# Twelve stack loads moved from SyncE's queue to ScalarE's, with all operations reordered

## The edit

The two blocks of six loads leave SyncE's program, where each was issued as four loads and then two. In ScalarE's program each load has a step of its own in a new table, `LOAD_AT`; the first of six waits as before for the stack and for the high part, the fifth for the low part. All other steps are new as well; the operations themselves, their shapes and their waits stay.

```diff
-    "rope_QA": 679, ... "split_q": 832, "split_q_lo": 1043, "load_q": 869, "rope_add_k": 1135, "split_k": 1134,
-    "split_k_lo": 1138, "load_k": 1437,
+    "rope_QA": 710, ... "split_q": 807, "split_q_lo": 861, "rope_add_k": 915, "split_k": 1089, "split_k_lo": 1215,
...
+LOAD_AT = [[821, 1009, 1019, 1059, 1061, 1085], [1237, 1251, 1340, 1341, 1369, 1376]]
...
 # SyncE
-            def load_terms(stack, part, terms, loaded):
-                for term in terms:
-                    for ab in range(2):
-                        sp.dma_start(rows_of(stack, 2 * term + ab, 0, SLOTS), parts[:, part, ab, :].bitcast(F32)).then_inc(loaded, 16)
...
-                        if (n := batch_at(AT[name], b, s)) is not None:
-                            own = stack[parity_at(AT[name], par)]
-                            sp.wait_ge(exp_full, past(EXPS * NG * (n - 1)))
-                            sp.wait_ge(qk_hi, 2 * n + i + 1)
-                            load_terms(own, 0, hi_terms, loaded)
-                            sp.wait_ge(qk_lo, 2 * n + i + 1)
-                            load_terms(own, 1, lo_terms, loaded)
...
 # ScalarE, behind the two splits
+                    for i, (stack, terms, loaded) in enumerate(((q_stack, (0, 2, 1), q_loaded), (k_stack, (0, 1, 2), k_loaded))):
+                        for j, t in enumerate(LOAD_AT[i]):
+                            if (n := batch_at(t, b, s)) is not None:
+                                if j == 0:
+                                    act.wait_ge(exp_full, past(EXPS * NG * (n - 1)))
+                                    act.wait_ge(qk_hi, 2 * n + i + 1)
+                                if j == 4:
+                                    act.wait_ge(qk_lo, 2 * n + i + 1)
+                                nc.scalar.dma_start(rows_of(stack[parity_at(t, par)], 2 * terms[j // 2] + j % 2, 0, SLOTS),
+                                                    parts[:, j // 4, j % 2, :].bitcast(F32)).then_inc(loaded, 16)
```

More of the change, by code:

```diff
@@ L42 @@
 AT = {
[3 rows of a table removed]
-    "rope_QA": 679, "rope_QB": 812, "rope_KA": 953, "rope_KB": 1033, "rope_add_q": 1032, "split_q": 832,
-    "split_q_lo": 1043, "load_q": 869, "rope_add_k": 1135, "split_k": 1134, "split_k_lo": 1138, "load_k": 1437,
[4 rows of a table removed]
-    "gather0": 2648, "gather1": 3046, "recip": 3098, "spread": 3209, "spread_read": 3431, "normalize": 3193,
-    "attn_hi": 3301, "attn_lo": 3228, "O0": 3386, "O0+": 3430, "O1": 3432, "O1+": 3433, "read_O0": 3398,
-    "read_O1": 3480, "store": 3707,
[3 rows of a table added]
+    "rope_QA": 710, "rope_QB": 712, "rope_KA": 842, "rope_KB": 859, "rope_add_q": 789, "split_q": 807,
+    "split_q_lo": 861, "rope_add_k": 915, "split_k": 1089, "split_k_lo": 1215, "V0": 818, "V0+": 899, "V1": 845,
[4 rows of a table added]
+    "recip": 2922, "spread": 3259, "spread_read": 3445, "normalize": 3198, "attn_hi": 3298, "attn_lo": 3200, "O0": 3274,
+    "O0+": 3277, "O1": 3284, "O1+": 3304, "read_O0": 3327, "read_O1": 3492, "store": 3662,
 }
 MAX_AT = [
[4 rows of a table removed]
[4 rows of a table added]
 ]
 TURN_AT = [
[4 rows of a table removed]
-]
[L69 to L72, removed]
[4 rows of a table added]
+]
+M_AT = [[1768], [2024], [2202], [2420]]
+HIGH_AT = [[1785], [2086], [2341], [2643]]
+LOW_AT = [[1737], [1977], [2234], [2628]]
+SEND_AT = [[1932, 2007], [2402, 2487], [2493, 2547], [2734, 2898]]
+LOAD_AT = [[821, 1009, 1019, 1059, 1061, 1085], [1237, 1251, 1340, 1341, 1369, 1376]]
 EXP_PE_AT = [
[4 rows of a table removed]
[4 rows of a table added]
 ]
 EXP_AT = [
[4 rows of a table removed]
-]
[L85 to L88, removed]
[4 rows of a table added]
+]
+MASK_AT = [[1938, 1972, 2089, 2175], [2231, 2270, 2362, 2375], [2384, 2561, 2594, 2612], [2627, 2733, 2850, 2851]]
+AV_AT = [[2075, 2076, 2141, 2146], [2269, 2338, 2373, 2404], [2465, 2650, 2671, 2687], [2818, 2840, 2912, 2940]]
+COPY_AT = [[2368], [2624], [2788], [3060]]
+GROUP_TABLES = (MAX_AT, TURN_AT, M_AT, HIGH_AT, LOW_AT, SEND_AT, LOAD_AT, EXP_PE_AT, EXP_AT, MASK_AT, AV_AT, COPY_AT)
 STEPS = sorted({t % SPAN for t in list(AT.values()) + [t for table in GROUP_TABLES for row in table for t in row]})
@@ L264, in exp_view, with rows_of @@
             return bank.rearrange("p (h t) -> p h t", h=2)
+        def rows_of(stack, r, slot, slots):
+            return stack[r:P:8, slot:slot + slots, :].rearrange("r h t -> r (h t)").bitcast(F32)
         block = ctx.enter_context(nc.Block())
@@ L281, in _ @@
                     sp.dma_start(bv_rows[LANE * q:LANE * q + LANE, e:e + 1], part.unsqueeze(1)).then_inc(c_in, 16)
-            def rows_of(stack, r, slot, slots):
-                return stack[r:P:8, slot:slot + slots, :].rearrange("r h t -> r (h t)").bitcast(F32)
             def lane_rows(stack, r, slot, slots):
                 return stack[r:P:LANE, slot:slot + slots, :].rearrange("r h t -> r (h t)").bitcast(F32)
-            def load_terms(stack, part, terms, loaded):
-                for term in terms:
-                    for ab in range(2):
-                        sp.dma_start(rows_of(stack, 2 * term + ab, 0, SLOTS), parts[:, part, ab, :].bitcast(F32)).then_inc(loaded, 16)
             def batch(b, par):
@@ L299, in batch @@
                         sp.dma_start(x_in[:, :, :], x_tiles[n]).then_inc(x_loaded, 16)
-                    for i, (name, stack, hi_terms, lo_terms, loaded) in enumerate((("load_q", q_stack, (0, 2), (1,), q_loaded),
-                                                                                   ("load_k", k_stack, (0, 1), (2,), k_loaded))):
-                        if (n := batch_at(AT[name], b, s)) is not None:
-                            own = stack[parity_at(AT[name], par)]
-                            sp.wait_ge(exp_full, past(EXPS * NG * (n - 1)))
-                            sp.wait_ge(qk_hi, 2 * n + i + 1)
-                            load_terms(own, 0, hi_terms, loaded)
-                            sp.wait_ge(qk_lo, 2 * n + i + 1)
-                            load_terms(own, 1, lo_terms, loaded)
                     for g in range(NG):
```

## The program it belongs to

```python
xn = layernorm(x)
Q, K, V = xn @ Wq.T + bq, xn @ Wk.T + bk, xn @ Wv.T + bv   # split into 16 heads of 16
Q, K = rope(Q), rope(K)
w = softmax(where(causal, Q @ K.T / sqrt(16), -1e9))
attn = (w @ V) @ Wo.T + bo
xp = xn shifted by one token (zeros first)
r = sigmoid((mu_r * xn + (1 - mu_r) * xp) @ W_r.T)
k = square(relu((mu_k * xn + (1 - mu_k) * xp) @ W_k.T))
out = x + attn + r * (k @ W_v.T)
```

## Where the time went without the edit

| | |
|---|---|
| median of three runs | 2006.15 us (1999.75 to 2007.65) |
| profiled execution | 2013.5 us, span 2011.8 us |
| TensorE matmul / weight load busy | 95% / 64% |
| DVE, ScalarE, GpSimd busy | 70%, 58%, 54% |
| an exponential of 512 columns on ScalarE, mean | 599 ns |
| DMA share of 16 engines, mean granted clock of TensorE | 42.3%, 0.976 |

### Its profile

The page is one execution under the profiler, slowest core; times in us unless marked ns, Lnnn a source line. Parts: engine busy times, 40 slices in busy tenths (PEclk is TensorE's granted clock), DMA queues, the critical chain, the costliest instruction groups (busy, mean ns, idle before and its releaser), DMA issues.

```text
span 2011.8 us, 40468 instructions
## 1 busy us (share of the span) xinstructions
PE 1903.3 (95%) x13956; PEld 1286.6 (64%) x13956; DVE 1411.7 (70%) x5046; ACT 1159.2 (58%) x2346; POOL 1092.9 (54%) x977
## 2 busy tenths in 40 slices
PE   1799999999999999999999999999999999999984
PEld 1566666666666666666666666676666666666652
DVE  5476777777777777777777777777777776777760
ACT  1265565666656665566566665556666655665652
POOL 3355555555664555655555565455565645555631
PEclk9899999999999999999999999999999999999987
DMA  2335443434444344544443454434454434344411
GB/s 63 85 81 112 110 109 89 103 86 109 109 109 108 84 101 89 119 103 109 97 98 90 101 119 104 108 76 98 93 119 103 109 91 101 86 109 106 106 46 44
DMA packets 139026, 195.05 MB, mean 97 GB/s; under 512 B 26920, under 2 KB 80296, under 8 KB 138824
## 3 DMA queue, kind: packets, MB, share of 16 engines
q1 hardware_dynamic: 138824, 192.47, 42.3%
HBM read 52.83 MB, written 18.87 MB: 36 GB/s over the span
## 4 chain that ended last, share of the span: by engine, by line
PE 63%; DMA 13%; DVE 7%; ACT 6%; SPq 4%; POOL 4%; issue 4%; POOLq 0%; ACTq 0%; DVEq 0%
PE unit_ps L379 25%; PE av_ps L454 11%; PE exp_ps L440 10%; PE unit_ps L370 8%; PE max_ps L424 8%; DMA rec<-rscratch 7%; POOL num L735 3%; DMA rscratch<-sums 3%; DMA sums<-av_sb 2%; ACT p_first L509 2%; ACT xa_hi L536 2%; DVE max_ps L589 2%; SPq L323 2%; DVE rot L625 1%; DVE tmp L625 1%
## 5 line engine op out<-in xcount | busy, mean ns | idle before, releaser
L589 DVE CUSTOM_DVE_ANT_0 max_ps<-max_ps,causal 128x128 f32<-128x128 f32 (+3 forms) x2048 | 956.6, 515 | 341.3 <-PE max_ps L424 334.9
L440 PE MATMUL exp_ps<-q_stack,k_stack 64*128 64x256 f32 (+2 forms) x2048 | 541.6, 372 | 23.4 <-ACT p_second L509 13.5
L424 PE MATMUL max_ps<-k_stack,q_stack 62*128 62x256 f32 (+2 forms) x2048 | 537.4, 372 | 5.7 <-issue 3.4
L509 ACT ACTIVATE p_first<-exp_ps 128x512 f32<-128x512 f32 x512 | 285.7, 599 | 236.8 <-PE exp_ps L440 231.4
L440 PEld LDWEIGHTS exp_ps<-q_stack,k_stack 64*128 64x128 f32 x2048 | 297.5, 186 | 193.1 <-ACT p_first L509 49.2
L424 PEld LDWEIGHTS max_ps<-k_stack,q_stack 62*128 62x128 f32 x2048 | 293.4, 187 | 183.7 <-issue 87.4
L509 ACT ACTIVATE p_second<-exp_ps 128x384 f32<-128x384 f32 x512 | 229.9, 489 | 194.3 <-PE exp_ps L440 190.7
L589 DVE DVE_READ_ACCUMULATOR2_ANT mx<- 128x1 f32 x2048 | 286.6, 140 | 0.0
L695 POOL TENSOR_SCALAR_AFFINE_SELECT p_first<-p_first 128x512 f32<-128x512 f32 x128 | 81.4, 636 | 353.9 <-ACT p_first L509 353.9
L509 ACT ACTIVATE p_third<-exp_ps 128x512 f32<-128x512 f32 x256 | 144.2, 591 | 81.1 <-PE exp_ps L440 80.9
L712 POOL TENSOR_TENSOR parts<-rot,parts 128x1024 fp32r<-128x1024 f32 x64 | 152.5, 2382 | 58.7 <-ACT parts L548 58.7
(11 more groups left out here) (137 smaller groups left out, 4487.1 us busy)
## 6 DMA issues: line engine op xcount, KB each, us to landing
q_stack<-parts SPq DMA_DIRECT2D x192, 256.0 KB, 5.0
k_stack<-parts SPq DMA_DIRECT2D x192, 256.0 KB, 6.9
x_in<-in_x SPq DMA_DIRECT2D x32, 512.0 KB, 3.8
y<-in_x SPq DMA_DIRECT2D x32, 512.0 KB, 3.9
num<-av_sb SPq DMA_DIRECT2D x256, 64.0 KB
rec<-rscratch SPq DMA_DIRECT2D x32, 512.0 KB, 4.8
out_x<-y SPq DMA_DIRECT2D x32, 512.0 KB, 2.9
q_stack<-negm_hi SPq DMA_DIRECT2D x128, 8.0 KB
```

Source lines behind the costliest of these rows:

```text
L424: last = nc.tensor.matmul(max_ps[:, t % MAX_BANKS, 2 * P * a:2 * P * a + keys], q_stack[par][rows, slot, P * qt:P * qt + P], k_stack[par][ ...
L440: last = nc.tensor.matmul(exp_view(u)[:, h, :], k_stack[par][rows, slot, P * kt:P * kt + P], q_stack[par][rows, slot, q0:S], start=True, s ...
L509: nc.scalar.activation(p_of[kt][:, h0:h0 + heads, :], view, ACT.Exp, scale=DK ** -0.5).then_inc(exp_done, 1)
L589: last = nc.vector.tensor_tensor_reduce(out=max_ps[:, t % MAX_BANKS, col:col + keys], in0=max_ps[:, t % MAX_BANKS, col:col + keys], in1=ca ...
```

## Timing with the edit

New time over old: 0.993, so faster.

| | kernel before | changed kernel | ratio, 95% interval |
|---|---|---|---|
| median, first chip (10 and 10 runs) | 2005.97 us | 1992.59 us | 0.993, 0.991 to 0.9949 |
| median, another chip (17 and 6 runs) | 1999.4 us | 1984.68 us | 0.9923, 0.9896 to 0.995 |
| profiled execution, first chip | 2013.5 us | 1991.24 us | |

A forecast was written before the change was run, and what follows sets the result against it. The prediction took TensorE to set the time, busy for 1903.3 of 2011.8 us. From 2006 us it took off 30 for late weight loads and added 16 for a new ScalarE wait: about 1992 us, range 1955 to 2040.

The forecast's parts named there:

- TensorE's own work sets the time: Whole kernel: TensorE is busy for 1903.3 of 2011.8 us, so another order can win mostly inside that busy time.
- weight loads that came late: TensorE's score matmuls of 256 columns: 304 and 311 ns against 281, estimated 54 us of late weights; 30 us won.
- loads spread and moved to another queue: Twelve loads a batch go from SyncE to ScalarE, ending runs of four 256 KB transfers; ScalarE has idle time for 384 issues.
- the new wait of ScalarE's split of the keys for the queries' loads: ScalarE, one exponential behind the last query load: 2 to 4 us a batch, 0.5 us exposed, 16 us in all.
- The strongest way to the other side: Two exponential banks let TensorE cover little: 1.2 us per stall shows in 32 batches, order wins nothing, 2045 us; slower 0.33.

## Review

### Why the prediction was right, and where its sum was not

The forecast was 1992 us, 0.7% faster; measured were 1992.59 us. The direction and the size came out, but most of the sum's terms were not what moved: a gain of 30 us that did not come where it was looked for stood against a cost of 16 us whose size is not settled. That the two met within 1 us of the measured time is luck.

**What made it faster.** The main cause is the new order of TensorE's own work: the stretches in which it multiplies over all 128 rows of its array ("full-row") take 39.49 us a batch for 40.04, 17.6 us over 32 batches, where 13.4 us were won on the first chip and 14.7 on another. The new order goes 25 times a batch, not 27 times, from full-row matmuls to the score matmuls over half the rows and back. With two such changes put into the changed kernel, and neither the loads nor other steps touched, it took 2014.5 us instead of 1984.7 on the same chip, at the same clock. Of these 29.8 us, 0.41 us a batch or 13 us lie in the full-row stretches, about as much as the whole gain. The rest lies in the score stretches, for the most part because each of the two changes leaves a single score matmul alone, which the kernel before never does; so 29.8 us is too high a price for its two changes. The Trainium skill, "TensorEngine Tiling (Array Packing)", Key Properties, says that a change of the tiling mode drains TensorE. The trace agrees: 0.21 us for a lone transposition that takes 0.03 us inside a full-row stretch.

That changes of kind cost time is shown by this; that their smaller number alone made the kernel faster is not. With one change fewer the old order took 2007.3 us for 1999.4, because what was saved came back as waits. In the kernel before and in three versions of it, one with that change fewer, one with a wait taken away and one with the loads issued by ScalarE, a batch took 58.7 to 58.8 us once the time lost to the clock is taken out; the changed kernel took 58.1 to 58.2. What holds the old order at that pace is open, and the forecast's premise that TensorE's own work sets the time is not borne out there. The saving needs the times of its loads as well: with the new order kept and the loads issued by SyncE at other times, the full-row stretches stayed at 39.44 us, but other waits made the kernel 1.1% slower than the kernel before.

**The granted clock.** Before, ScalarE's copy of the normalized attention waited for GpSimd in every batch with two exponentials behind it, TensorE idled 0.5 us, and in ten of 28 batches the clock then fell from 2.4 to 1.2 GHz; in the changed kernel it fell in three. Over the runs on one chip, with means of 2001.4 and 1984.7 us, the mean granted clock was 0.979 before and 0.984 changed. Time times one minus clock, taken run by run, is about 41 and 32 us, so by this estimate 9 of the 16.7 us, about half, appear as clock. That the clock is a cause of its own is not shown: in two versions of the old order, with that copy moved behind the exponentials and with ScalarE as issuer of the loads, no fall was left in the same 28 batches, and the kernel took 0.9981 and 1.0016 of the time. The waits had moved on.

**Step: weight loads that came late, 30 us to be won.** Wrong. The means of the score matmuls of 256 columns, 304 and 311 ns, were read as a loss of 54 us against the 281 ns of a full-row matmul; they were 304 and 320 ns afterwards, and the score stretches took 18.71 us a batch for 18.67. Two score matmuls on different rows start together, so the duration of one holds the other's time too and can't be set against 281 ns. The waits of the weight loads for DVE's maxima and for ScalarE's first exponentials did shrink, 78.3 to 52.9 us and 49.2 to 33.3, but that for the second exponentials rose from 35.4 to 72.5.

**Step: loads spread and moved to another queue.** The queries' loads land sooner, 3.4 us for 5.0, but another queue alone won nothing: the old order with ScalarE as issuer, where they landed after 4.0 us, took 1.0016 of the time. The Trainium skill, "DMA: Bandwidth & Descriptors", Issuing engines are not separate DMA queues, says that a second issuing engine saves only the time of issuing. The run agrees. The issues did run beside ScalarE's work, as forecast: in the trace one of 0.54 us begins with an exponential of 0.60 us.

**Step: the new wait of ScalarE's split of the keys for the queries' loads.** Right in kind and, at the lower end, in size: 2 to 4 us forecast, 2.0 us measured, 61.0 us in all. What of it shows, put at 0.5 us a batch, is not settled. The stretch of nine score matmuls behind it takes 2.5 us, where stretches of seven take 0.7, so it may be over 1 us. Both attempts to take it away by issuing loads earlier made the kernel slower, 2104 and 2044 us: the loads then ran beside the gather of the softmax sums, or the small rows of the maxima came late, 39.0 us of waits for 11.0. Another buffer for the split values, which would remove the wait without moving a transfer, was not tried.

**The strongest way to the other side**, 1.2 us of each stall exposed and nothing won by the order, 2045 us in all, fell because the order did win in the full-row stretches; its first half may well hold.

### What to carry to other kernels

Where matmuls of different row counts share TensorE, count the changes between the kinds and put lone small matmuls inside a stretch of their own kind; read the cost from start to start, not from durations that overlap. A wait that is taken away on a loaded in-order engine can come back one step later, as it did here in two versions of the old order, so look at what the freed engine does next, and do not take a higher granted clock for a shorter time. A transfer that is moved earlier is not landed earlier if it meets another: check what runs beside it.

### What was not expected of the hardware

- A transposition of 128 columns takes 0.03 us to the next start inside a full-row stretch and 0.21 us alone between score matmuls; with a single score matmul left behind it, one change there and back cost about 0.5 us (29.8 us for 64 of them).
- A 256 KB load issued 0.6 us behind another and beside small writes landed after 4.3 us (median of 22 batches), and after 3.0 us when issued 2.4 us behind the other.
- The kernel before took 1991 to 2006 us on the chips used, so ratios were compared and not times. On the three chips where each run's clock is on record, the medians were 1991, 1999 and 1999 us at mean granted clocks of 0.983, 0.979 and 0.980; span times clock is 1956 to 1958 us on all three, an estimate by which nearly all of the difference is clock.
